# Graph transformer layer: attention codes ahead of the graph layers, first row maxima between the graph products

**Profile.** How to read it: one execution, slowest core, us unless ns; L and a number is a source line. 1 busy time by engine, 2 the same in 40 slices (tenths; PEclk the granted TensorE clock), 3 DMA queues, 4 the chain that set the end, 5 groups by cost and what they waited for, 6 DMA issues and landing times. The chain is left out here.

```text
span 1016.6 us, 12978 instructions
## 1 busy us (share of the span) xinstructions
PE 850.5 (84%) x4969; PEld 576.6 (57%) x4969; DVE 561.8 (55%) x889; ACT 278.6 (27%) x422; POOL 247.4 (24%) x196
## 2 busy tenths in 40 slices
PE   3658997998888677699898989499949999999992
PEld 2547886565477565433332323177745788777771
DVE  4739992221145656558585832145575555655576
ACT  2320000110144333355554657202130111010122
POOL 6000001111000000046675767563370000000014
PEclk9768997989988988889998989889979999999997
DMA  4000001000010000030000002020000101110002
GB/s 143 12 21 1 1 1 16 3 0 1 0 53 21 11 1 1 1 123 10 19 10 18 11 19 72 17 67 28 1 21 21 42 21 41 41 40 22 21 8 92
DMA packets 26163, 26.75 MB, mean 26 GB/s; under 512 B 9139, under 2 KB 17363, under 8 KB 26114
## 3 DMA queue, kind: packets, MB, share of 16 engines
q1 hardware_dynamic: 25394, 25.23, 8.3%
q10 hardware_dynamic: 720, 0.84, 0.3%
HBM read 20.81 MB, written 2.56 MB: 23 GB/s over the span
## 5 line engine op out<-in xcount | busy, mean ns | idle before, releaser
L1184 POOL TENSOR_TENSOR attention_both<-attention_prob 125x836 f32<-125x836 f32 x60 | 117.9, 1972 | 220.5 <-ACT attention_prob L1205 220.5
L1771 PE MATMUL finish_ps<-mixing_mixed_lo,whole_graph_hi 128*125 128x512 f32 x480 | 119.3, 401 | 24.9 <-DVE mixing_x_tiles L1565 12.6
L1205 ACT ACTIVATE attention_prob<-attention_ps,layer_inv_temp 125x836 f32<-125x836 f32 x120 | 114.8, 958 | 86.5 <-PE attention_ps L1290 82.8
L1771 PEld LDWEIGHTS finish_ps<-mixing_mixed_lo,whole_graph_hi 128*125 128x125 f32 x480 | 87.7, 188 | 56.0 <-issue 18.6
L1241 DVE TENSOR_REDUCE attention_part_max<-attention_ps 125x2 f32<-125x836 f32 x90 | 89.3, 1026 | 49.4 <-PE attention_ps L1326 49.4
L1302 PE MATMUL attention_ps<-attention_prob,whole_values 125*32 125x418 f32 x960 | 114.5, 550 | 0.9 <-ACT attention_prob L1205 0.7
L769 PE MATMUL graph_ps<-nodes_adj,nodes_projected 125*128 125x500 f32 (+1 forms) x240 | 85.5, 517 | 0.0
L1565 DVE SCALAR_TENSOR_TENSOR mixing_x_tiles<-finish_ps,finish_share,mixing_x_tiles 125x512 f32<-125x512 f32 x80 | 59.4, 748 | 43.3 <-PE finish_ps L1771 43.3
L1668 ACT ACTIVATE finish_affine<-finish_ps,finish_bias 128x500 f32<-128x500 f32 (+1 forms) x48 | 29.0, 609 | 192.7 <-PE finish_ps L1762 187.6
L1468 POOL TENSOR_TENSOR mixing_x_tiles<-mixing_x_tiles,whole_values 125x512 f32<-125x512 f32 x10 | 12.8, 1282 | 240.4 <-ACT mixing_x_tiles L1674 240.4
L1762 PE MATMUL finish_ps<-whole_q_codes,finish_w_hi 128*128 128x500 f32 (+1 forms) x192 | 67.8, 353 | 1.1 <-DVE mixing_x_tiles L1611 1.1
(11 more groups left out here) (292 smaller groups left out, 1549.2 us busy)
## 6 DMA issues: line engine op xcount, KB each, us to landing
finish_raw<-in_L_ffn_W SPq DMA_DIRECT2D x16, 512.0 KB, 3.8
attention_spread<-attention_inverse SPq DMA_DIRECT2D x96, 26.1 KB, 1.9
prelude_x_tiles<-in_x SPq DMA_DIRECT2D x5, 500.0 KB
mixing_x_tiles<-in_x SPq DMA_DIRECT2D x1, 2500.0 KB
out<-mixing_x_tiles SPq DMA_DIRECT2D x10, 250.0 KB
codes_raw<-in_L_mix_qkv_w SPq DMA_DIRECT2D x8, 256.0 KB, 2.6
prelude_raw<-in_L_mix_qkv_w SPq DMA_DIRECT2D x4, 256.0 KB, 6.8
attention_raw<-in_L_gnn_W SPq DMA_DIRECT2D x4, 256.0 KB, 4.3
```

Source lines behind the costliest of these rows:

```text
L1184: nc.gpsimd.tensor_tensor(both[:, b % 2, :, :], prob[:, 2 * b % 4, :, :], prob[:, 2 * b % 4 + 1, :, :], ALU.add).then_inc(s["both_ready"], 1)
L1205: nc.scalar.activation(prob[:, n % 4, :, :], ps[0:R, bank:bank + 2, 0:THIRD], ACT.Exp, scale=inv_temp[:, 0:1]).then_inc(s["prob_ready"], 1)
L1771: last = nc.tensor.matmul(ps[0:R, 6 + t % 2, :], h[:, k, at], w[:, k, :], start=(k == 0 and i == 0), stop=(k == k2 - 1 and i == 2))
```

**Old kernel.**

| | before |
|---|---|
| median of 3 runs | 1019.03 us (1014.25 to 1020.82) |
| profiled execution | 1018.48 us, span 1016.6 us |
| TensorE (PE) busy | 850.5 us, 84% |
| VectorE (DVE) busy | 561.8 us, 55% |
| ScalarE (ACT) busy | 278.6 us, 27% |
| granted TensorE clock, mean | 0.916 of full speed |

**Computes.**

```python
xn = _layernorm(x)                       # x: 1250 nodes x 512
# graph: three convolutions over 40000 edges, then a 512x512 layer
out = segment_sum(h[s] * (dinv[s] * dinv[d])[:, None], d) + b     # h = x @ W, widths 256, 128, 128
x1, x2, x3 = relu(conv(xn, W1)), relu(conv(x1, W2)), relu(conv(x2, W3))
graph = concatenate([x1, x2, x3], 1) @ W4.T + b4
# attention over 16 splats in each of 8 heads
q, k, v = split(xn @ qkv_w.T)
d2 = |tok|^2 + |centers|^2 - 2 tok . centers
codes = exp(-d2 * inv_var) * eff_amps                      # for tok in (q, k)
attn = softmax(codes_q . codes_k / temp)
mixed = (attn @ v) @ out_w.T
x = x + graph + mixed
x = x + expert_layer(layernorm(x))       # 8 experts, two chosen; not touched here
```

**Change tried.**

- `prelude`: the five loads of `x` alternate between two queues; the split of a tile comes later behind its turn (three PSUM banks in place of two), `project` runs four tiles behind; the turns of the value weights move into the loop.
- `edges` takes over the work on the splat centers, and the loading and splitting of the first two units of query and key weights.
- `attention_codes` comes before the graph layers, without the maxima and without its first two loads.
- `graph_and_maxima`: the 30 maxima go between the products of the first graph layer's two gathers, in the order of source tiles, two after one source tile and one after the next. Waits between gather, scaling and projection count strips of nodes, not whole layers. The shift rows leave by DMA before the second layer.

```diff
 # prelude
-            return ps[:, t % 2, 0:blocks * R].rearrange("p (k n) -> p k n", n=R)
+            return ps[:, t % 3, 0:blocks * R].rearrange("p (k n) -> p k n", n=R)
...
-            for n in range(loads):
+            for n in range(0, loads, 2):
                 sp.dma_start(x_tiles[:, 2 * n:2 * n + 2, :], x[2 * n * R:2 * (n + 1) * R, :].rearrange("(t p) n -> p t n", p=R)).then_inc(x_in[n], 16)
...
+            for n in range(1, loads, 2):
+                act.dma_start(x_tiles[:, 2 * n:2 * n + 2, :], x[2 * n * R:2 * (n + 1) * R, :].rearrange("(t p) n -> p t n", p=R)).then_inc(x_in[n], 16)
...
+                if 3 <= t <= tiles + 2:
+                    high_of(t - 3)
+                if tiles <= t < tiles + blocks:
+                    v_high(t - tiles)
+                if t >= 6:
+                    rows_out(t - 6)
...
-                if t >= 2:
-                    low_of(t - 2)
+                if t >= 4:
+                    low_of(t - 4)
+                if t > tiles:
+                    v_low(t - tiles - 1)
...
+            for t in range(tiles + 4):
+                if t < tiles:
+                    turn(t)
+                if t >= 4:
+                    project(t - 4)
...
+                if t in (7, 8):
+                    v_turn(t - 7)
...
+                if t in (tiles + 1, tiles + 2):
+                    v_turn(t - tiles + 1)
 # edges, VectorE behind the loop
             dve.sem_inc(adj_ready, 1)
+            move_centers()
+            for u in range(2):
+                dve.wait_ge(w_hi_ready, u + 1)
+                nc.vector.tensor_tensor(w_lo[:, u, :, :], turned(u), w_hi[:, u, :, :].bitcast(F32), ALU.subtract)
+            read_masks()
+            weigh_centers()
             dve.wait_ge(root_ready, 1)
             nc.vector.reciprocal(dinv[:, :], root[:, :])
 # attention_codes, TensorE
-                if first_max <= n <= last_max:
-                    maximum(2 * (n - first_max))
                 if n >= 2:
                     measure(n - 2)
...
-                if first_max <= n <= last_max:
-                    maximum(2 * (n - first_max) + 1)
 # graph_and_maxima, VectorE
+            def maximum(m):
+                t, c = divmod(m, 3)
+                dve.wait_ge(max_done, m + 1)
+                nc.vector.tensor_reduce(part_max[:, :, t, c], ps[0:R, 6:8, 0:THIRD], AX.X, ALU.max).then_inc(max_free, 1)
+
+            for t in range(tiles):
+                rows(0, t)
+            for done in range(2):
+                for m in range(parts * per_chunk):
+                    maximum(parts * per_chunk * done + m)
+                for c in range(parts):
+                    scale(done, c)
...
 # graph_and_maxima, TensorE
+            def gather(n, m, done):
+                for t in range(tiles):
...
+                    for c, (x0, x1) in enumerate(chunks):
...
+                        last = nc.tensor.matmul(ps[:, 3 * (done % 2) + c, 0:x1 - x0], projected[:, t, m * 128:(m + 1) * 128],
+                                                adj[0:R, t, x0:x1], start=(t == 0), stop=(t == tiles - 1))
...
+                    if n == 0:
+                        for c in range(2):
+                            own = 2 * t + c
+                            if own % 4 != 3:
+                                maximum(parts * per_chunk * done + own - own // 4)
+
+            def maximum(i):
+                t, c = divmod(i, 3)
+                if i:
+                    pe.wait_ge(max_free, i)
+                for h in range(2):
+                    last = nc.tensor.matmul(ps[0:R, 6 + h, 0:THIRD], q_codes[half_of(h), 0, t * R:(t + 1) * R],
+                                            k_codes[half_of(h), 0, key_starts[c]:key_starts[c] + THIRD], start=True, stop=True)
+                last.then_inc(max_done, 1)
```

More of the change, by code:

```diff
@@ L58, with prelude @@
 HALF = THIRD // 2
-def prelude(nc, a, ident, ones, x_hi, x_lo, projected, v_hi, v_lo, adj, keys, group_of, group_col, rounds_i, eps):
+def prelude(nc, a, ident, ones, x_hi, x_lo, projected, v_hi, v_lo, raw, adj, keys, group_of, group_col, rounds_i, eps):
     x, graph_w1 = a["x"], a["L0_gnn_W1"]
@@ L184, in high_of, with v_high @@
                 nc.scalar.copy(x_hi[:, :, t * R:(t + 1) * R], turned_view(t)).then_inc(s["hi_ready"], 1)
+            def v_high(j):
+                act.wait_ge(s["v_turned"], j + 1)
+                nc.scalar.copy(v_half(v_hi, j), v_view(j)).then_inc(s["v_hi_ready"], 1)
             def rows_out(t):
                 act.wait_ge(s["projected"], t + 1)
-                nc.scalar.copy(projected[:, t, :], ps[0:R, 2 + t % 2, 0:hidden]).then_inc(s["rows_out"], 1)
+                nc.scalar.copy(projected[:, t, :], ps[0:R, 3 + t % 2, 0:hidden]).then_inc(s["rows_out"], 1)
             act.wait_ge(s["zeroed"], 3)
-            for t in range(tiles + 3):
+            for t in range(tiles + 6):
                 if t < tiles:
@@ L339, in project, with v_turn @@
                     for m, (left, right) in enumerate(((x_hi, w1_hi), (x_hi, w1_lo), (x_lo, w1_hi))):
-                        last = nc.tensor.matmul(ps[0:R, 2 + t % 2, 0:hidden], left[:, k, at], right[:, k, :], start=(k == 0 and m == 0),
+                        last = nc.tensor.matmul(ps[0:R, 3 + t % 2, 0:hidden], left[:, k, at], right[:, k, :], start=(k == 0 and m == 0),
                                                 stop=(k == blocks - 1 and m == 2))
                 last.then_inc(s["projected"], 1)
[L344 to L361, removed]
+            def v_turn(j):
                 pe.wait_ge(raw_in[j % 2], 16 * (j // 2 + 1))
@@ L385, in edges @@
     products = 3 * blocks
+    heads, splats, depth = a["base_centers"].shape
+    pairs = heads // 2
     per_batch = -(-tiles * products // batches)
@@ L398, in edges @@
         root = sb("root", [R, tiles])
+        base = sb("base", [128, pairs, 128])
+        delta = sb("delta", [128, pairs, 128])
+        log_scale = sb("log_scale", [128, pairs])
+        log_amp = sb("log_amp", [128, pairs])
+        move = sb("move", [128, 1])
+        move_exp = sb("move_exp", [128, 1])
+        move_one = sb("move_one", [128, 1])
+        move_rec = sb("move_rec", [128, 1])
+        move_by = sb("move_by", [128, 1])
+        temp = sb("temp", [R, 1])
+        temp_max = sb("temp_max", [R, 1])
+        centers = sb("centers", [128, pairs, 128])
+        center_sq = sb("center_sq", [128, pairs])
+        scales = sb("scales", [128, pairs])
+        clipped = sb("clipped", [128, pairs])
+        scale_sq = sb("scale_sq", [128, pairs])
+        var_eps = sb("var_eps", [128, pairs])
+        inv_var = sb("inv_var", [128, pairs])
+        amps = sb("amps", [128, pairs])
+        kept_amp = sb("kept_amp", [128, pairs])
+        from_center = sb("from_center", [128, pairs])
+        mask_rows = sb("mask_rows", [1, 3, 128])
+        keep_rows = sb("keep_rows", [128, 1])
+        center_f = sb("center_f", [128, pairs, 128])
+        squares = base
         ps = banks("ps", 8)
@@ L426, in _ @@
             nc.gpsimd.memset(row_hot[:, :, :, R:128, :], 1.0).then_inc(numbers_in, 1)
+            for tile in (base, delta):
+                nc.gpsimd.memset(tile[:, :, :], 0.0)
+            nc.gpsimd.memset(log_scale[:, :], 0.0)
+            nc.gpsimd.memset(log_amp[:, :], 0.0)
+            nc.gpsimd.memset(mask_rows[:, :, :], 0.0)
+            nc.gpsimd.memset(head_sum[:, :].bitcast(F32), 0.0).then_inc(cleared, 1)
+            pool.wait_ge(cleared, 1)
+            for h in range(2):
+                at = CODES * h
+                nc.gpsimd.memset(mask_rows[:, 0, at + splats:at + 2 * splats], 1.0)
+                nc.gpsimd.memset(mask_rows[:, 1, at + 2 * splats:at + 3 * splats], 1.0)
+                nc.gpsimd.memset(mask_rows[:, 2, at:at + 3 * splats], 1.0)
+                last = nc.gpsimd.memset(head_sum[depth * h:depth * (h + 1), at:at + 3 * splats].bitcast(F32), 1.0)
+            last.then_inc(cleared, 1)
         @block.scalar
         def _(act):
+            act.wait_ge(loaded, 16 * 26)
+            nc.scalar.activation(move_exp[:, :], move[:, :], ACT.Exp, scale=-1.0).then_inc(exps, 1)
+            nc.scalar.activation(scales[:, :], log_scale[:, :], ACT.Exp).then_inc(exps, 1)
+            nc.scalar.activation(amps[:, :], log_amp[:, :], ACT.Exp).then_inc(exps, 1)
             act.sem_inc(rows_out, 2)
@@ L436, in _ @@
                     nc.scalar.copy(values[:, t, :], ps[0:R, t % 2, 0:width]).then_inc(rows_out, 1)
+            for u in range(2):
+                act.wait_ge(w_turned, u + 1)
+                nc.scalar.copy(w_hi[:, u, :, :], turned(u)).then_inc(w_hi_ready, 1)
+            act.wait_ge(centers_turned, 1)
+            nc.scalar.mul(center_hi[:, :, :], ps[:, 4, :].rearrange("p (n m) -> p n m", n=pairs), -2.0).then_inc(halved, 1)
+            nc.scalar.mul(center_f[:, :, :], ps[:, 4, :].rearrange("p (n m) -> p n m", n=pairs), -2.0).then_inc(halved, 1)
             act.wait_ge(degree_turned, 1)
@@ L525, in _ @@
                         value(n)
```

(218 more changed lines are left out.)

478 lines of the change are left out of this document (117 added, 361 removed).

**Effect.** Run time went down by 3.6%.

The changed kernel takes 980.79 us (median of 3 runs, 979.44 to 983.05) against 1019.03 us before: ratio 0.9637, 95% interval 0.9578 to 0.9696. That is 38 us less; the forecast was 974 us, 956 to 994.

The account below looks back on a forecast made before the run. Ahead of attention, one engine chain after another sets the end, so time saved there comes off it. Codes 58, graph -30, seams 8 and prelude 10 sum to 46 us, near 974 us; range 956 to 994 in 8 cases of 10.

Parts of the forecast that it names:

- the prelude: Prelude: a lag of four tiles and turns of v inside the loop remove most of VectorE's 1.35 us waits; 10 us saved.
- the graph: First graph layer's gathers: taking in the 30 maxima, ten pairs of source tiles take 71 to 76 us; 30 us given back.
- the seams: Between stages: codes' first loads under the edges, splat preparation behind them, chunked waits about 1.5 us a layer; together 8 us.
- The codes: Attention codes: fifteen steps with two maxima, 7.25 us each, become plain steps of 3.36 us; 58 us saved.
- The feared half clock: Gathers: broken by waits, they run at half the clock, 43 us more; part of the slower case, about 1056 us; slower 0.03.
- the splat work: Behind the edges: splat preparation moved there beside the degree transfer, worth about 1 us, within the seams' 8 us.

**Why the prediction was right, and the step of it that failed.**

The measured 980.79 us lie in the range of 956 to 994 us around 974, by the mechanism that was named. The main cause is the new place of the 30 first maxima. Left out of the kernel before, they are worth 56.7 us (1016.55 to 959.9 us); left out of the changed kernel, 29.2 us of the span (977.4 to 948.2 us). The difference, about 27 us, is most of the 38 us gained. Without the maxima the two kernels stand 9.7 us apart, which is all that the rest of the change is worth.

The sum of the forecast, 58 - 30 + 8 + 10 = 46 us, makes 973 and not 974 us. That it came within 7 us is partly luck: the prelude fell 13 us short of its term, while the graph and the seams gave 8 to 9 us more than theirs.

- **The codes, forecast 58 us shorter, measured 57.4.** The forecast took the length of plain steps (3.36 us) and of steps with two maxima (7.25 us), three of each from the same stage, and multiplied the difference by 15. That it held to within a microsecond is luck in part. Steps with two maxima last 6.5 us at the full granted clock and 7.6 to 8.7 us where the clock falls to half for a while. The three that were taken hold one of the slow ones, and their mean is near that of all fifteen, 108.14 / 15 = 7.21 us; the three steps from 352.86 to 372.36 us, 6.50 each, would have given 47 us.
- **Why a maximum cost so much there.** More than half of it was not the work of the reductions (2 x 1.03 us a step) but their place. VectorE takes its queue in order, and the first reduction of a step stood behind three operations that wait for ScalarE, which waits for TensorE's projection; TensorE in turn waited for that reduction before its second maximum and so before the next projection. This ring made the step. With the first reduction put ahead of those three operations, and nothing else changed, the kernel before takes 984.54 us: the step falls to 4.88 us, and 32 us come back without any stage being moved. Of VectorE's queue the Trainium skill says the same ("DVE: scalar operands, raw-bit mode, write accounting and state across instructions", "Flops that outlive an instruction": "The DVE's queue is one in-order queue"); the trace agrees, with a product done at 365.24 us and reduced only at 367.27 us, behind those three operations. Part of the 32 us came back through TensorE's clock: the mean granted clock of the steps with maxima was 0.87 with the long waits and 1.00 without them, by estimate 108.14 - 15 x 6.51, some 10 us, which the forecast did not separate.
- **The graph, forecast 30 us longer, measured 26.5 in the gathers.** The forecast gave two source tiles with three maxima 7.1 us, and they take 6.95. Without maxima a tile takes 42.19 / 20 = 2.11 us. With a single maximum it takes 2.68, 0.57 more, the reduction being covered by the next three strips; with two in a row it takes 6.95 - 2.68 = 4.27 us, for the second also waits 1.12 us. VectorE had little else in its queue there, three scalings at the end of each gather. The feared half clock did not come: the granted clock of the stretch is 1.00 although TensorE waits about 1.1 us five times in each gather.
- **The seams between the stages and the finer waits, forecast 8 us, measured 13**: 9.9 in the seams, 3.1 in the later graph layers. No run split this further.
- **The prelude, forecast 10 us shorter: this step failed.** The waits of 1.35 us for ScalarE's copy did go, but the edges began only 0.7 us earlier and ended 3.4 us later than before. The forecast counted the new pipeline of the prelude and gave the second queue for x no term at all. The queue of ScalarE also carries the edge lists, and behind two loads of 500 KB the list lands so late that VectorE waits 9.29 us for it. With all loads of x on one queue again the list is there in time, the edges begin 8.2 us earlier, and the kernel takes 972.13 us (ratio 0.9568, interval 0.9549 to 0.9588, against 0.9637 with two queues). The new pipeline was worth 8.9 us at the start of the edges, nearly what the forecast said; the loads took it back. The Trainium skill warns of the other half of that idea ("DMA: Bandwidth & Descriptors", "Issuing engines are not separate DMA queues"): loads issued from several engines run on the same 16 DMA engines and interleave, which saves issue time only. The trace agrees in that the two queues brought nothing: the first tile of x is used at 10.33 us, with one queue at 9.51 us.
- **The edges themselves, for which the forecast had no term, took 4.1 us longer** (68.39 to 161.00 us, before 69.12 to 157.61). 2.7 us of it lie behind the first one-hot products, where ScalarE gave TensorE its two free banks only after 26 small loads had landed, at 85.4 us, and TensorE waited 2.25 us. With that grant moved ahead of the loads the interval from the first one-hot products to the last addition fell from 79.8 to 76.9 us, as short as before. The forecast had priced the splat work that this stage took over at its end, not the loads at its beginning. The whole kernel did not gain by the grant in the one run made, 979.63 us; the other 1.4 us, ahead of the one-hot products, stay open.

**What to carry to other kernels.**

When one engine waits for another in every step of a pipeline, look first at what stands ahead of the awaited instruction in the other engine's queue: here the order of two calls alone was worth 32 us, and with it the maxima cost 24.6 us in their old place, no more than the 29.2 us of the new one. When work is to be fitted between other products, price it by the gap that covers its answer: a maximum behind three strips cost 0.57 us, a second one directly behind it 1.6 us more. A price per step that is read from a few steps holds only as far as their granted clock is that of the rest. And before loads are spread over a second queue, look at what that queue already carries and who waits for it.

**What the runs showed of the hardware.**

One and the same VectorE operation was three times as long beside an operation of GpSimd as without one. The operation that forms the moved centers, 128x512 with two inputs from SBUF, took 2.44 us before, while GpSimd ran a subtraction on 128x1250 elements, and 0.75 us in the changed kernel, where GpSimd is idle. In the timelines of the kernel before (two lines) and after (the last):

```profile
198.49 2.44 DVE L684 SCALAR_TENSOR_TENSOR graph_centers<-graph_delta,graph_move_by,graph_base 128x512 f32<-128x512 f32 x1
...
197.56 2.83 POOL L644 TENSOR_TENSOR whole_graph_lo<-graph_kept,whole_graph_hi 128x1250 fp32r<-128x1250 f32 x1
```

```profile
161.97 0.75 DVE L550 SCALAR_TENSOR_TENSOR edges_centers<-edges_delta,edges_move_by,edges_base 128x512 f32<-128x512 f32 x1
```

VectorE's operation ends at 200.93 us, about half a microsecond after GpSimd's (200.39), as if it had waited for it. The Trainium skill says so ("SBUF — State Buffer", "Who interferes with whom"): an instruction of VectorE with two SBUF inputs contends with one of GpSimd that reads SBUF, and the one that comes second is held up. These rows agree: VectorE's operation started second (198.49 us, GpSimd's at 197.56). No run here took GpSimd's operation away alone.
